# Four-bit weight decoding rebuilt: four two-slope activations and two clamps per tile in place of six bounded terms

### What is the reference?

```python
NF4 = [-1.0, -0.6962, -0.5251, -0.3949, -0.2844, -0.1848, -0.0911, 0.0,
       0.0796, 0.1609, 0.2461, 0.3379, 0.4407, 0.5626, 0.7230, 1.0]   # 16 levels

def dequant4(codes, absmax):                 # one absmax per 64 inputs of a row
    o, i = codes.shape
    w = NF4[codes].reshape(o, i // 64, 64) * absmax[:, :, None]
    return w.reshape(o, i)

x = layernorm(x + self_attention(x))         # 16 heads, 512 keys, rotary, causal, d = 1024
x = layernorm(x + fake_quant(x) @ fake_quant(ctx))
Wg, Wu, Wd = dequant4(g).T, dequant4(u).T, dequant4(d).T    # codes: int32; 1024 x 2752 and 2752 x 1024
y1 = x @ Wg + x @ g_lora_a @ g_lora_b
y2 = x @ Wu + x @ u_lora_a @ u_lora_b
x3 = relu(y1) * y2
x  = layernorm(x + x3 @ Wd + x3 @ d_lora_a @ d_lora_b)
```

### What does the change do?

One tile at a time, not pairs. Each tile now takes four Prelu activations on ScalarE (two of them in a chain from SBUF to SBUF, two into PSUM), two clamps of the code on GpSimd, two additions on VectorE, the second of which writes the ring slot, and one product with the scales on GpSimd, in place. The rows of the weight matrices are dealt so that each partition's scales stay the same over several tiles: there is one tensor of scales for each group of 8, 4, or 2 tiles (4 gate/up tiles make one group), loaded whole by one DMA into one of three slots. All 22 tiles of down are spilled. The order of stages is now 28 tiles, 8 tiles, 2 tiles and 28 tiles. The factor -0.155 of the levels is moved into copies of x and h. The rotary gather uses twice as many, smaller DMAs, which puts each head in 64 neighbouring partitions, and GpSimd's masked copies of q are dropped.

```diff
-SPILL = 16
+SPILL = FT
 RING = 16
-A_DUOS = 9
-B_DUOS = 6
-X_DUOS = 1
-EARLY = A_DUOS + B_DUOS + X_DUOS
+A_TILES = 28
+B_TILES = 8
+X_TILES = 2
+EARLY = A_TILES + B_TILES + X_TILES
 LATE = 11
-CODES = 6
-ACCS = 4
-assert 2 * EARLY <= RING + SPILL
-SLOPE = 0.30380719900131226
-SHIFT = 1.0
-BUMPS = [
-    (0.026764046400785446, -0.0617765337228775, None),
-    (0.022239219397306442, -0.07752583175897598, 0.10422014445066452),
-    (0.008617909625172615, -0.04576299712061882, 0.04241310432553291),
-    (0.02810714952647686, -0.21338745951652527, 0.11490384743839807),
-    (0.15513600409030914, -0.17758452892303467, 1.9558866024017334),
+CODES = 4
+SCALES = 3
+BUFS = 2
+STAGES = 2
+AHEAD = 3
...
+SLOPES = [
+    ("u", -0.13756461441516876, 0.5990722179412842, 0.936927855014801),
+    ("u", -1.3091703653335571, 0.36565372347831726, 1.2283164262771606),
+    ("a", -9.506756782531738, 7.82009744644165, 1.1132519245147705),
+    ("b", 0.19405053555965424, -1.8693650960922241, 1.3472281694412231),
 ]
-STEPS = len(BUMPS)
-LINEAR = 4
+OFFSET = -6.412272930145264
+CLAMP_A = (6.93408727645874, 11.634881019592285)
+CLAMP_B = (0.8552981019020081, 13.752264976501465)
+UNIT = -0.15513597428798676
...
+    def load_scales(self, eng, p):
+        if p not in VISITS:
+            return
+        v = VISITS.index(p)
+        if v >= SCALES:
+            eng.wait_ge(self.weight_ready, VISITS[v - SCALES + 1])
+        n = (p - SPILL) % TILES
+        wide = CHUNKS[GU_TILES[n][0]] if n < len(GU_TILES) else W
+        eng.dma_start(self.scale_rows[:, v % SCALES, 0:wide], self.scales[group_of(p), :, 0:wide]
+                      ).then_inc(self.scale_landed[v % SCALES], 16)
...
+    def feed(self, eng, p):
+        if p + AHEAD < TILES:
+            self.load_codes(eng, p + AHEAD)
+            self.load_scales(eng, p + AHEAD)
+        if 0 <= p - AHEAD < SPILL:
+            self.store(eng, p - AHEAD)
+    def bend(self, act, p, j):
+        kind, scale, _, alpha = SLOPES[j]
+        slot = p % BUFS
+        src = (self.code[:, p % CODES], self.bent[:, slot], self.bent[:, slot], self.clamp_a[:, slot])[j]
+        out = (self.bent[:, slot], self.bent[:, slot], self.term_a[:], self.term_b[:])[j]
+        done = (self.first_bent, self.second_bent, self.a_ready, self.b_ready)[j]
+        self.nc.scalar.activation(out, src, ACT.Prelu, bias=self.bias[:, j:j + 1], scale=scale, alpha=alpha
+                                  ).then_inc(done, 1)
+    def first_bend(self, act, p):
         act.wait_ge(self.code_landed[p % CODES], 16 * (p // CODES + 1))
...
+        wait(act, self.a_ready, p - BUFS + 1)
+        self.bend(act, p, 0)
+    def second_bend(self, act, p):
+        act.wait_ge(self.first_bent, p + 1)
+        self.bend(act, p, 1)
     def term(self, act, stage):
...
+        p, j = divmod(stage, STAGES)
+        if p == 0 and j == 0:
+            self.first_bend(act, 0)
+            self.second_bend(act, 0)
+        if j == 0:
+            if p + 1 < TILES:
+                self.first_bend(act, p + 1)
+            act.wait_ge(self.second_bent, p + 1)
+            wait(act, self.a_added, p)
+            self.bend(act, p, 2)
+        else:
+            if p + 1 < TILES:
+                self.second_bend(act, p + 1)
+            act.wait_ge(self.clamp_a_ready, p + 1)
+            wait(act, self.b_added, p)
+            self.bend(act, p, 3)
     def step(self, dve, stage):
...
+        p, j = divmod(stage, STAGES)
+        total = self.sum[:, p % BUFS]
         if j == 0:
...
+            dve.wait_ge(self.clamp_b_ready, p + 1)
+            dve.wait_ge(self.a_ready, p + 1)
+            self.nc.vector.scalar_tensor_tensor(out=total, in0=self.term_a[:], scalar=OFFSET, in1=total,
+                                                op0=ALU.add, op1=ALU.add).then_inc(self.a_added, 1)
             return
...
+        if 0 <= p - RING < SPILL:
+            dve.wait_ge(self.spill_stored[p - RING], 16)
+        elif p - RING >= SPILL:
+            dve.wait_ge(self.weight_used, p - RING - SPILL + 1)
+        dve.wait_ge(self.a_added, p + 1)
+        dve.wait_ge(self.b_ready, p + 1)
+        self.nc.vector.tensor_tensor(self.ring[:, p % RING], self.term_b[:], total, ALU.add).then_inc(self.b_added, 1)
+    def clamp(self, pool, p):
+        src, slot = self.code[:, p % CODES], p % BUFS
+        pool.wait_ge(self.code_landed[p % CODES], 16 * (p // CODES + 1))
+        wait(pool, self.b_ready, p - BUFS + 1)
+        self.nc.gpsimd.tensor_scalar(self.clamp_a[:, slot], src, CLAMP_A[1], CLAMP_A[0], ALU.min, ALU.max
+                                     ).then_inc(self.clamp_a_ready, 1)
+        wait(pool, self.b_added, p - BUFS + 1)
+        self.nc.gpsimd.tensor_scalar(self.sum[:, slot], src, CLAMP_B[1], CLAMP_B[0], ALU.min, ALU.max
+                                     ).then_inc(self.clamp_b_ready, 1)
+    def scale(self, pool, p):
+        v, n = visit_of(p), (p - SPILL) % TILES
+        pool.wait_ge(self.b_added, p + 1)
+        pool.wait_ge(self.scale_landed[v % SCALES], 16 * (v // SCALES + 1))
+        slot, rows = self.ring[:, p % RING], self.scale_rows[:, v % SCALES]
+        if n < len(GU_TILES):
+            wide = CHUNKS[GU_TILES[n][0]]
+            rows = rows[:, 0:wide].unsqueeze(1).broadcast_to([P, W // wide, wide])
+            slot = slot.rearrange("p (k n) -> p k n", n=wide)
+        self.nc.gpsimd.tensor_tensor(slot, slot, rows, ALU.mult).then_inc(self.weight_ready, 1)
     def on_gpsimd(self, pool, first, end):
         if first == 0:
...
+            self.clamp(pool, 0)
+        for p in range(first, end):
+            if p + 1 < TILES:
+                self.clamp(pool, p + 1)
+            self.scale(pool, p)
-RUNS = [6, 4, 1, 0, 5, 5, 1, 0, 5, 6, 6, 6]
+RUNS = [8, 7, 2, 1, 6, 7, 2, 1, 6, 6, 6, 4]
...
-                        sp.dma_start(dst[e * HD:(e + 1) * HD, pair + k, 0:wide],
-                                      rotated[k * HD:(k + 1) * HD, n % 2, e, 0:wide]).then_inc(gathered[n % 2], 16)
+                    for k in range(GH):
+                        row = k % 2 * HD + e * HALF
+                        sp.dma_start(dst[row:row + HALF, pair + k // 2, 0:wide],
+                                     rotated[k * HALF:(k + 1) * HALF, n % 2, e, 0:wide]).then_inc(gathered[n % 2], 16)
...
-                    down(by[AHEAD[0]:AHEAD[1]], halves=(0,))
+                    down(by[6:10], halves=(0,))
                 gate_up(c, 1)
                 if c == NC - 3:
-                    down(by[:AHEAD[0]], halves=(0,), start=0)
+                    down(by[:6], halves=(0,), start=0)
             gate_up(NC - 1, 0)
             down(by[:4], halves=(1,), start=1)
             gate_up(NC - 1, 1)
-            down(by[4:AHEAD[1]], halves=(1,))
+            down(by[4:10], halves=(1,))
             turn_h(NC - 1)
-            down(rest[:2])
-            down(by[AHEAD[1]:14])
+            down(by[10:14])
...
-            down(rest[2:4])
-            down(rest[4:])
...
```

More of the change, by code:

```diff
@@ L90, in __init__ @@
         self.code = sb("code", [P, CODES, W], I32)
-        self.acc = sb("acc", [P, ACCS, W])
+        self.bent = sb("bent", [P, BUFS, W])
+        self.clamp_a = sb("clamp_a", [P, BUFS, W])
+        self.sum = sb("sum", [P, BUFS, W])
+        self.scale_rows = sb("scale_rows", [P, SCALES, W])
         self.ring = sb("ring", [P, RING, W])
-        self.bias = sb("term_bias", [P, STEPS])
-        self.first_term_slot = sb("first_term", [P, W])
-        self.second_term_slot = sb("second_term", [P, W])
@@ L96, in __init__ @@
-        self.terms = ctx.enter_context(nc.psum_tensor("terms", [P, 2, W], F32))
+        self.bias = sb("slope_bias", [P, len(SLOPES)])
+        self.term_a = ctx.enter_context(nc.psum_tensor("term_a", [P, W], F32))
+        self.term_b = ctx.enter_context(nc.psum_tensor("term_b", [P, W], F32))
         self.code_landed = [sem(f"code_landed{i}") for i in range(CODES)]
-        self.scale_landed = [sem(f"scale_landed{i}") for i in range(RING)]
-        self.first_ready = sem("first_ready")
-        self.term_ready = sem("term_ready")
@@ L101, in __init__ @@
-        self.linear_ready = sem("linear_ready")
-        self.step_done = sem("step_done")
+        self.scale_landed = [sem(f"scale_landed{i}") for i in range(SCALES)]
+        self.clamp_a_ready = sem("clamp_a_ready")
+        self.clamp_b_ready = sem("clamp_b_ready")
+        self.first_bent = sem("first_bent")
+        self.second_bent = sem("second_bent")
+        self.a_ready = sem("a_ready")
+        self.b_ready = sem("b_ready")
+        self.a_added = sem("a_added")
+        self.b_added = sem("b_added")
@@ L127, in load_scales @@
[L127 to L155, removed]
-        act.wait_ge(self.code_landed[p % CODES], 16 * (p // CODES + 1))
-        wait(act, self.linear_ready, LINEAR * duo)
-        self.nc.scalar.activation(self.first_term_slot[:], self.code[:, p % CODES], ACT.Relu, scale=BUMPS[0][0],
-                                  bias=self.bias[:, 0:1]).then_inc(self.first_ready, 1)
```

(160 more changed lines are left out.)

117 lines of the change are left out of this document (40 added, 77 removed).

### Where does the old version spend its time?

One profiled execution on the slowest core, in us unless ns is written; L12 is line 12 of the kernel. 1 busy time (PEld: TensorE's weight loads), 2 busy tenths in 40 slices (PEclk: granted clock), 3 DMA queues, 4 the chain that ended last, 5 costly groups with the idle time before them and its releaser, 6 DMA issues. The chain is left out here.

```text
span 558.5 us, 4313 instructions; the slowest of 8 cores (539.7 to 558.5 us)
## 1 busy us (share of the span) xinstructions
PE 407.6 (73%) x1088; PEld 197.7 (35%) x1094; DVE 468.9 (84%) x478; ACT 364.5 (65%) x379; POOL 396.0 (71%) x243
## 2 busy tenths in 40 slices
PE   2895879969999676686766138959964759467894
PEld 1342724554444234344522015323321223144361
DVE  1778067939788799999999797898999999999994
ACT  3725042715877585857786548877988888888860
POOL 5376108444677797696999608799899999998950
PEclk9987768878888987988697576979977787769997
DMA  8999968797797796572789105998897878677900
GB/s 235 295 266 237 287 175 226 222 299 224 223 297 227 234 266 215 190 200 55 214 259 234 66 1 149 279 321 215 207 228 211 197 219 214 192 191 174 284 37 39
DMA packets 35448, 115.93 MB, mean 208 GB/s; under 512 B 5632, under 2 KB 6784, under 8 KB 35360
## 3 DMA queue, kind: packets, MB, share of 16 engines
q1 hardware_dynamic: 33696, 109.37, 70.1%
q10 hardware_dynamic: 1728, 6.29, 4.1%
HBM read 104.11 MB, written 8.91 MB: 202 GB/s over the span
## 5 line engine op out<-in xcount | busy, mean ns | idle before, releaser
L171 ACT ACTIVATE terms<-code,term_bias 128x1024 f32<-128x1024 int32 x264 | 293.3, 1117 | 114.7 <-DVE acc L196 109.7
L196 DVE SCALAR_TENSOR_TENSOR acc<-terms,acc 128x1024 f32<-128x1024 f32 x264 | 310.4, 1217 | 29.4 <-ACT terms L171 20.9
L231 POOL TENSOR_TENSOR ring<-acc,ring 128x1024 f32<-128x1024 f32 x65 | 175.4, 2720 | 107.6 <-DVE acc L196 78.2
L971 PE MATMUL gu<-ring,x2T 128*128 128x512 f32 (+1 forms) x192 | 98.0, 664 | 37.7 <-POOL ring L231 37.7
L386 PE MATMUL qkv_acc<-x_all,w_qkv_slots 128*128 128x512 f32 x128 | 72.0, 732 | 17.0 <-DMA w_qkv_slots<-in_w_qkv 17.0
L214 POOL TENSOR_SCALAR acc<-code 128x1024 f32<-128x1024 int32 x66 | 74.0, 1122 | 14.3 <-DMA code<-in_codes 9.2
L224 POOL TENSOR_TENSOR acc<-acc,first_term 128x1024 f32<-128x1024 f32 x33 | 80.5, 2441 | 4.1 <-ACT first_term L158 1.6
L184 DVE SCALAR_TENSOR_TENSOR acc<-second_term,acc 128x1024 f32<-128x1024 f32 x33 | 73.3, 2221 | 10.6 <-POOL second_term L219 10.3
L971 PEld LDWEIGHTS gu<-ring,x2T 128*128 128x128 f32 x192 | 41.7, 227 | 90.9 <-issue 54.7
L388 PE MATMUL qkv_acc<-w_qkv_slots,x_all 128*128 128x512 f32 x128 | 65.7, 684 | 1.3 <-DMA w_qkv_slots<-in_w_qkv 1.3
L386 PEld LDWEIGHTS qkv_acc<-x_all,w_qkv_slots 128*128 128x128 f32 x128 | 29.3, 232 | 57.9 <-issue 39.0
(11 more groups left out here) (112 smaller groups left out, 336.9 us busy)
## 6 DMA issues: line engine op xcount, KB each, us to landing
ring<-in_scales SPq DMA_DIRECT2D x132, 256.0 KB, 8.3
code<-in_codes SPq DMA_DIRECT2D x54, 512.0 KB, 6.0
w_qkv_slots<-in_w_qkv SPq DMA_DIRECT2D x24, 512.0 KB, 12.4
spill<-ring SPq DMA_DIRECT2D x16, 512.0 KB, 9.6
late<-spill SPq DMA_DIRECT2D x16, 512.0 KB, 10.1
code<-in_codes ACTq DMA_DIRECT2D x12, 512.0 KB, 10.7
ctx_raw<-in_ctx SPq DMA_DIRECT2D x8, 512.0 KB, 4.6
wo_slots<-in_w_o SPq DMA_DIRECT2D x8, 512.0 KB, 7.7
```

The costliest lines, as they stand in the source:

```text
L171: self.nc.scalar.activation(self.terms[:, t % 2], self.code[:, p % CODES], ACT.Relu, scale=BUMPS[j][0], bias=self.bias[:, j:j + 1]).then_i ...
L196: self.nc.vector.scalar_tensor_tensor(out=acc, in0=self.terms[:, t % 2], scalar=BUMPS[j][2], in1=acc, op0=ALU.min, op1=ALU.add).then_inc(s ...
L231: self.nc.gpsimd.tensor_tensor(slot, self.acc[:, p % ACCS], slot, ALU.mult).then_inc(self.weight_ready, 1)
L971: last = nc.tensor.matmul(to, x2T[:, kt], tile[:, k * wide:(k + 1) * wide], start=kt == 0, stop=False)
```

### What were the times without the change?

| what | value |
|---|---|
| times of 3 runs | 550.64, 558.75, 560.47 us (median 558.75) |
| profiled execution, slowest of 8 cores | 558.5 us (cores 539.7 to 558.5) |
| first instruction after the barrier to self-attention | 190.7 us |
| first instruction after the barrier to the cross product | 305.4 us (ScalarE) |
| first instruction of decoding in the feed-forward | 335.25 us (ScalarE) |
| busy over the span | PE 73%, DVE 84%, ACT 65%, POOL 71% |
| moved by DMA | 115.93 MB, mean 208 GB/s |

### What happened to the run time?

Change in run time: -3.9%.

The changed kernel takes 534.1 us (median of 5 runs, 530.75 to 538.23) against 558.75 us before (550.64 to 560.47). The ratio is 0.961, with a 95% interval from 0.951 to 0.971. So it is faster by 3.9%, while 505 us (488 to 530) had been forecast. In some executions the cores of one die run longer at a lower granted clock; such executions are in the medians but not in the ratio, which is why the medians alone would give 4.4%. The profiled execution takes 529.0 us on its slowest core. It was the fastest of the five (530.75 us), whereas the 558.5 us of the profile before lie near the top of that kernel's times. So the 29.5 us between the two profiles are more than the 24.7 us between the medians.

The account below looks back on a forecast made before the run. The prediction took decoding to set the pace where it acts, its limit moving from VectorE to GpSimd; projections 192, self-attention 97, cross product 26 and feed-forward 190 us summed to 505 us, range 488 to 530 us.

Parts of the forecast that it names:

- the decoding goes over from VectorE to GpSimd: Decoding: VectorE falls to about 2.4 us a tile, and GpSimd becomes the limit at 5.0 us.
- the late start: Feed-forward before: first scale rows waited for used ring slots, transfer ending at 363.8 us; now decoding resumes some 12 us in.
- 28 tiles now against 34 before: Feed-forward: 28 tiles decoded at 5.1 us each, 143 us, against 34 at 6.0 us before.
- self-attention: 97 us forecast: Self-attention: from 115 to about 97 us, with 8 tiles for 12, VectorE freed, and heads on TensorE and GpSimd setting it.
- The term of 5.1 us a tile: Feed-forward: decoding takes 5.1 us for each of 28 tiles, 143 us.
- the term forecast: Feed-forward: 143 us for decoding 28 tiles at 5.1 us each.
- The rest, forecast at 36 us: Feed-forward: the tail from the last hidden chunk to the end stays near its earlier 36 us.
- the added codes and spill stores would be paid by fewer scale loads: Projections: scales coming once per group about pay for added codes and spills; 192 us, from 190.7 us before.
- a danger: Strongest way to no gain: projection weights held up, 40 us more there, tail 15 us longer from reading down back; 560 us.
- The cross product: Cross product stage: shorter additions bring it from 30 to 26 us.
- ScalarE's price: Decoding on ScalarE: four activations a tile at 1.117 us, 4.5 us, if Prelu costs what Relu does.

### Why the change gave 3.9%, and why the forecast of 505 us was too low

**The main cause of the gain is the shorter round per weight tile in the feed-forward, 4.69 us on GpSimd instead of 6.06 us on VectorE.** Before, VectorE needed eight additions of 1.2 us and one of 2.46 us for a pair of tiles, 6.06 us a tile on the chain that ended last. After, VectorE needs 2.45 us a tile and GpSimd sets a round of 4.69 us, with ScalarE's four activations, 4.49 us, close behind. The feed-forward fell from 223.3 to 197.3 us, 26.0 of the 29.5 us between the two profiled executions (on the median of the eight cores from 219.0 to 196.0 us). With one more clamp per tile in that stage alone the round was 5.81 us, the stage 223.6 us, and the kernel took 560.6 us, as slow as before the change. The forecast said that the decoding goes over from VectorE to GpSimd, at about 5 us a tile, and it did.

The 26.0 us can be split by the traces. From the first to the last of the 28 gate and up tiles that are decoded in this stage it took 160.3 us before and 139.3 us after: 21.0 us. The first of them was scaled 17.1 us into the stage before and 13.3 us after: 3.8 us. What follows the last of them became 1.1 us shorter. The forecast took the late start for larger than it was: the transfer of scale rows that ended at 363.8 us was that of the second pair, and the first pair had been scaled from 352.3 us on. The forecast also set 28 tiles now against 34 before. But the 6 tiles of down that are no longer decoded in this stage had come after the last gate and up tile. They could shorten only what follows it, and that is 45.9 us before and 44.7 us after.

**The step of the forecast that failed is self-attention: 97 us forecast, 110.6 us measured.** It was to fall that far because VectorE was freed and then the heads on TensorE and GpSimd would set the time. It fell from 114.7 to 110.6 us only. The forecast counted GpSimd's work and not the order of it: with one tile at a time GpSimd empties a context buffer, waits until the next context tile has landed in it, 3.3 to 4.2 us each time, and only then decodes on; its round was 12.3 us. With nothing changed but the order in GpSimd's program, decoding first and scaling the context tile after it, the round was 8.95 us, the stage 91.6 us, and the kernel 514.8 us, which is 19 us less. That is the largest part of the missing gain, and it was a wait that the change itself had made: in pairs, GpSimd's waits for the same context loads were 1.9 us in all, and now they were 25.1 us.

**The feed-forward came out at 197.3 us instead of 190 by errors that partly cancel.** The term of 5.1 us a tile was too long: the product takes 2.36 us rather than 2.72, as VectorE has no addition of two SBUF operands any more, and a clamp 1.05 rather than 1.12. But 12.6 us went into two waits near the end of decoding, where VectorE and ScalarE stand in program order before TensorE's work on hidden chunk 4, the last but one. So the stretch from the first scaled tile to the last hidden chunk was 143 us, the term forecast, and by luck. The rest, forecast at 36 us, took 41 us, since TensorE had 5.4 us of products of down before it turned the last chunk. The remaining 2 us are the start, 13.3 us for 12, and the forecast's own sum, as 12 + 143 + 36 is 191. With the product and the copy of hidden chunk 4 moved to later places, together with the context order, the feed-forward took 185.8 us and the kernel 503.7 us. That is close to the time forecast, and it was reached only after both order waits were removed.

**The projections took 196.4 us instead of 192**, and 198.7 to 199.6 us in three other runs with the same code there. That the added codes and spill stores would be paid by fewer scale loads failed: TensorE waited 54.2 us for projection weights against 31.2 us before. With six tiles fewer in that stage, and its stage numbers moved to fit, TensorE waited 32.9 us, and the stage took 186.9 us. The forecast had named a danger, 40 us of growth there and 15 us in the tail from reading down back. The growth of the projections was real and small, 5.7 us. The tail grew by 5 us, but not by reading back: TensorE waited for no tile that was read back.

**The cross product** took 24.7 us, where 26 us had been forecast. The misses add up: 13.6 + 7.3 + 4.4 - 1.3 = 24.0 us, from 505 to 529 us. The median of the five executions, 534.1 us, is 5 us above that profiled one and 4 us above the range; without the miss in self-attention it would have lain inside.

**ScalarE's price was right.** The four Prelu took 1.106 to 1.141 us each where Relu took 1.117 and 1.138 us, and both kernels load tables twice in all, 1283 ns each. The Trainium skill, page "ScalarE activation tables: per-element evaluation and per-set limits", section "What a function is on this engine", says that with the same operands an instruction costs the same whichever table it reads. The trace agrees: from the codes in SBUF to SBUF a Prelu took 1.141 us and a Relu 1.138 us.

### What carries over to other kernels?

When work is cut into smaller rounds, look in every in-order program for a load whose buffer the same engine has just freed: in pairs the load has time, one by one it stands in the way, and moving one call over another was worth 19 us here. Sum the engine's round with its waits, not its busy time alone. After a change of the limiting engine, redo the places at which the other engines wait for TensorE, which were worth 11 us here. When fewer rounds are counted as a gain, look whether the rounds left out stood before or behind the work that ended last. To prove which engine paces a stage, add one known instruction per round to it and see how much comes out at the end.

### What did the runs show of the hardware?

GpSimd's product of two SBUF operands depends on what VectorE does beside it. These two rows (tile ring, before and after: min/median/max ns) are the same kind of instruction:

```profile
L231 POOL TENSOR_TENSOR ring<-acc,ring x65: 2340/2366/3412, 31.2 to 543.0; 128x1024 f32<-128x1024 f32 x65
```

```profile
L249 POOL TENSOR_TENSOR ring<-ring,scale_rows x66: 2340/2359/2380, 16.5 to 481.9; 128x1024 f32<-128x1024 f32 x66
```

Before, pairs of products took 5.64 and 5.65 us in the feed-forward while VectorE's addition of two SBUF operands, begun beside them, took 2.46 us, where the shortest of its kind took 1.206 us. Which of the two is held up depended on which began first. At 495.50 us the addition began about 1 us into a product; it took 2.46 us, and the next product, begun beside it, 3.34 us. At 360.44 us the addition began 0.04 us before a product of GpSimd; it took 1.23 us and the product 3.38 us. After, every addition has one operand in PSUM, takes 1.22 us, and no product takes over 2.38 us. The Trainium skill, page "GPSIMD Engine Reference", section "Specifications", says that GpSimd shares its SBUF interfaces with VectorE and contends with VectorE instructions that have two SBUF inputs. The trace agrees with it: 2.36 us alone, up to 3.41 us beside such an addition.

TensorE's busy time was no measure of its work in self-attention. It was busy 38.69 and 41.29 us of two windows of 50 us at a granted clock of 0.63 and 0.72, with 2.07 us for a pair of score products where the granted clock was 0.50 (the level of 1.2 GHz) and 1.12 us where it was 1.00 (2.4 GHz). With most of GpSimd's waits gone the same stage ended 19 us earlier, at 0.74 and 0.84.
